# When y is scaled, copied and when the values load in an attention loop

**Profile.** How to read it: one execution, slowest core, us unless ns; L and a number is a source line. 1 busy time by engine, 2 the same in 40 slices (tenths; PEclk the granted TensorE clock), 3 DMA queues, 4 the chain that set the end, 5 groups by cost and what they waited for, 6 DMA issues and landing times.

```text
span 1275.3 us, 21892 instructions
## 1 busy us (share of the span) xinstructions
PE 1194.6 (94%) x6356; PEld 629.0 (49%) x6356; DVE 991.1 (78%) x1265; ACT 753.7 (59%) x924; POOL 273.4 (21%) x363
## 2 busy tenths in 40 slices
PE   6999889999999999989999995999999999998997
PEld 5777523333333333379767772333333333333985
DVE  4876368889888888877878663888888888888774
ACT  3434157777777777751343422777777777776322
POOL 3141222232131131111011321131131222121110
PEclk9999889999999999989999997999999999998999
DMA  6044824264263261121220448063363353411201
GB/s 258 11 166 165 131 75 58 61 117 53 64 117 49 68 109 41 34 69 34 67 69 1 165 130 174 1 112 49 74 106 51 77 94 57 84 35 34 68 34 67
DMA packets 43590, 102.98 MB, mean 81 GB/s; under 512 B 10304, under 2 KB 18624, under 8 KB 36800
## 3 DMA queue, kind: packets, MB, share of 16 engines
q1 hardware_dynamic: 43520, 102.14, 35.3%
HBM read 59.92 MB, written 25.43 MB: 67 GB/s over the span
## 4 chain that ended last, share of the span: by engine, by line
PE 43%; DVE 24%; DMA 15%; issue 10%; ACT 3%; SPq 2%; POOL 1%; DVEq 1%; ACTq 0%; POOLq 0%
DVE acc L1174 17%; PE pc L579 10%; DMA rden<-rden_scratch 7%; PE pd L505 6%; DMA den_scratch<-den 6%; PE pd L493 3%; PE pc L702 3%; PE pc L479 3%; PE pb L470 3%; ACT probs L837 2%; PE pb L702 2%; PE pd L702 2%; PE pb L524 2%; DVE acc L1169 2%; PE pc L524 2%
## 5 line engine op out<-in xcount | busy, mean ns | idle before, releaser
L1174 DVE TENSOR_TENSOR acc<-acc,probs 128x1024 f32<-128x1024 f32 (+2 forms) x528 | 561.0, 1063 | 80.2 <-POOL probs L925 24.3
L579 PE MATMUL pc<-probs,vb 128*64 128x512 f32 (+3 forms) x2560 | 527.9, 547 | 2.2 <-DMA vb<-slots 1.3
L925 POOL TENSOR_SCALAR_AFFINE_SELECT probs<-probs 128x256 f32<-128x256 f32 x256 | 187.5, 743 | 635.6 <-ACT probs L837 635.2
L579 PEld LDWEIGHTS pc<-probs,vb 128*64 128x64 f32 x2560 | 163.3, 138 | 266.6 <-issue 231.5
L837 ACT ACTIVATE probs<-pa 128x1024 f32<-128x1024 f32 (+2 forms) x208 | 179.8, 865 | 165.9 <-PE pa L566 140.1
L837 ACT ACTIVATE probs<-pb 128x1024 f32<-128x1024 f32 (+1 forms) x224 | 213.0, 951 | 44.4 <-DVE acc L1174 33.0
L837 ACT ACTIVATE probs<-pd 128x1024 f32<-128x1024 f32 (+2 forms) x208 | 184.7, 888 | 32.7 <-DVE acc L1174 24.6
L566 PEld LDWEIGHTS pa<-qs,ks 49*128 49x128 f32 x416 | 39.4, 186 | 152.7 <-ACT probs L837 97.5
L566 PE MATMUL pb<-qs,ks 49*128 49x512 f32 (+1 forms) x448 | 91.7, 403 | 21.6 <-ACT probs L837 21.6
L566 PE MATMUL pa<-qs,ks 49*128 49x512 f32 (+2 forms) x416 | 96.3, 459 | 12.7 <-DMA qs<-shift_scratch 9.7
L566 PE MATMUL pd<-qs,ks 49*128 49x512 f32 (+2 forms) x416 | 87.1, 414 | 14.0 <-ACT probs L837 10.8
(11 more groups left out here) (139 smaller groups left out, 1467.4 us busy)
## 6 DMA issues: line engine op xcount, KB each, us to landing
vb<-slots SPq DMA_DIRECT2D x16, 1024.0 KB, 11.3
rden<-rden_scratch SPq DMA_DIRECT2D x32, 512.0 KB, 6.1
qs<-qk_scratch SPq DMA_DIRECT2D x96, 128.0 KB
ks<-qk_scratch SPq DMA_DIRECT2D x96, 128.0 KB
qk_scratch<-q_parts SPq DMA_DIRECT2D x8, 1024.0 KB, 4.2
qk_scratch<-k_parts SPq DMA_DIRECT2D x8, 1024.0 KB, 4.2
x_sb<-in_x SPq DMA_DIRECT2D x8, 512.0 KB, 3.6
out<-x_sb SPq DMA_DIRECT2D x8, 512.0 KB, 3.0
```

What stands on the lines that cost most here:

```text
L579: last = mm(pc[h * LAT:(h + 1) * LAT, c % 2, off:], vb[par][:, j, h * LAT:(h + 1) * LAT], probs[u % NP_BUF][:, h, off:], start=u in FIRST, ...
L925: g.affine_select(out=tile, in_=tile, compare_op=ALU.is_ge, fill=0.0, base=0, pattern=[[0, 2], [1, P]], channel_multiplier=-1).then_inc(ma ...
L1174: v.tensor_tensor(a, a, probs[u % NP_BUF][:, :, off:], ALU.add).then_inc(summed, 1)
```

**Starting point.**

- time, median of 3 runs: 1274.04 us (1273.04 to 1278.92)
- profiled execution, its time: 1276.99 us
- profiled execution, its span: 1275.3 us
- PE busy: 1194.6 us (94%)
- DVE busy: 991.1 us (78%)
- ACT busy: 753.7 us (59%)
- granted TensorE clock, mean: 0.975
- chain that ended last: PE 43%; DVE 24%; DMA 15%; issue 10%
- of it, DMA rden<-rden_scratch: 7%
- of it, DMA den_scratch<-den: 6%
- one pair's turn, 396.10 to 445.30: 49.20 us: PE 47.44, DVE 41.88, ACT 36.83 busy, clock 0.97
- the turn ahead of it, 346.90 to 396.10: 49.20 us: PE 46.79, DVE 42.80, ACT 37.40 busy, clock 1.00

**Computes.**

```python
att = jnp.einsum('bthl,bshl->bhts', qc, k) * SCALE
att = jnp.where(causal[None, None], att, -jnp.inf)
att = jax.nn.softmax(att, axis=-1)
y = jnp.einsum('bhts,bshl->bthl', att, v).reshape(Bv, Tv, N_HEAD * LATENT)
return y @ Wo + bo
```

**Change tried.** The pair's first sums, the second `D` in ORDER, go from turn 29 to turn 32. EXPED is NP_BUF's value of 5 rather than 4, which makes a unit's wait for its exponential another number than its wait for the addition ahead of it (before, both were the same number). The two scalings of y follow units 30 and 33, not 23 and 26. The values of the pair after next load behind the reciprocals' transfers, not ahead of them. The copies of y follow the sixth unit behind a chunk's last one, not the fourth; for a pair's last chunk this is unit 6 of the next pair, not unit 4.

```diff
-    ORDER = ('0123', 'ffff0D123', 'ffffffff0123', 'ffffDffffffff0123')
+    ORDER = ('0123', 'ffff0D123', 'ffffffff0123', 'fffffffDfffff0123')
...
-    EXPED = RING + 1
+    EXPED = RING + 2
     GROUPS = NCH // 2
-    SCALE_AT = (LAST[2], LAST[2] + 3)
+    SCALE_AT = (30, 33)
...
-            def load_pair(b, p, par):
-
-                load_qk(b, p, par)
-                load_values(p, par)
-
...
                         with sp.If(pp < PAIRS // 2 - 1):
...
-                            load_pair(b, later, par)
+                            load_qk(b, later, par)
...
                         reciprocals(n)
+                        with sp.If(pp < PAIRS // 2 - 1):
+                            later = nc.s_assert_within(pp * 2 + (par + 2), 0, PAIRS - 1,
+                                                       skip_runtime_bounds_check_because="the last turn is left out")
+                            load_values(later, par)
...
                         for c in range(NCH - 1):
-                            if u == LAST[c] + 4:
+                            if u == LAST[c] + 6:
                                 y_copy(n, pp * 2 + par, c)
-                        if u == 4 and par == 0:
+                        if u == 6 and par == 0:
                             with act.If(pp > 0):
                                 y_copy(n0 - 1, the_pair_before(pp), NCH - 1)
-                        if u == 4 and par == 1:
+                        if u == 6 and par == 1:
                             y_copy(n0, pp * 2, NCH - 1)
```

**Effect.** Faster: a run takes 3.0% less time than it did.

The changed kernel takes 1237.67 us, the median of 4 runs (1235.38 to 1241.04), against 1273.54 us for the kernel before in the same comparison: a ratio of 0.9699, with a 95% interval of 0.9664 to 0.9734. It is 36 us faster, and the forecast range of 1250 to 1280 us lies wholly above it.

The account below looks back on a forecast made before the run. TensorE and VectorE were taken to share the limit, leading in turn. From 1274 us, minus 24 us for VectorE's ended waits and plus 13 us for TensorE's copy stalls gave 1263 us, range 1250 to 1280 us.

Parts of the forecast that it names:

- the gain: VectorE's additions start 1.8 us earlier and it stays fed; 1.7 us per pair comes through, 14 times: minus 24 us.
- the copy's stall: At the pair's start, y's copy behind unit 6 holds TensorE's unit 4 value product 0.9 us, 15 times: plus 13 us.
- The wait at the scaling: VectorE loses 25.7 us in 14 waits at y's first scaling; with scalings at units 30 and 33 it doesn't wait.
- TensorE and VectorE take turns in leading: In one 49.2 us pair turn, TensorE busy 47.4 us and VectorE 41.9 us share the limit, alternately leading.
- The values behind the chain make it 4 us earlier: In the load queue, values issued behind the denominators' and reciprocals' chain let that chain come some 4 us earlier.
- The later sums keep VectorE fed: Later second sums let unit 28 arrive sooner, so VectorE should stay fed; no separate size given.
- The differing counts cost nothing: In VectorE's queue, one more register operation per full block, 40 ns, runs ahead of time and costs nothing.
- The way to the slower side: Stalls at the pair's start lower TensorE's clock, 1.2 us more per pair; half the gain: 1293 us worst; slower 0.16.
- the case of half the turns: The fall of TensorE's clock at the pair's start comes in half of the turns: near 1283 us.

**Why the prediction was wrong.**

The main cause of the 36 us is that VectorE no longer waits for DMA. The kernel before stood 25.7 us at the scaling of y until the broadcast reciprocals landed, and 8.4 us at the reciprocal until the denominators came back; in the changed kernel the first is 0.0 us, and the reciprocals have 0.4 us of idle time, none of it put down to DMA. That the scalings' place is what does most of it is shown by the changed kernel with them back behind units 23 and 26: VectorE waits 37.4 us there and the time is 1292.0 us, 54 us more. The late scalings alone give 16 us (1258.7 us against 1274.6 us), as other waits then grow: at the reciprocal from 8.4 to 13.0 us, and for exponentials ahead of additions from 4.0 to 13.1 us. The rest needs the two other moves. On a chip where the kernel before took 1277.9 us, the changed kernel took 1252.7 us with the values' load put back ahead of the chain, and 1253.5 us with the sums put back at turn 29; by the ratios to the kernel before that is 12.5 and 13.5 us lost.

Two terms of the sum failed, about half each by the whole times: the gain, put at 24 us, which left out the wait at the reciprocal and gave the later sums no term, and the copy's stall, charged in full at 13 us. Point by point:

- **The wait at the scaling, and that moving the scaling removes it: right.** 25.7 us became 0.0, in the changed kernel and with the scalings late alone.
- **The gain, put at 1.7 us per turn and 24 us: too small.** I counted only the wait at the scaling. The wait at the reciprocal, 4.7 us in six turns, was put at nothing without a reason; the one turn that I read, from 404.27, happens to have none. Put back into the changed kernel at 0.87 us per turn, it made a turn 0.90 us longer. The later sums had no term of their own either, and are worth 0.80 us per turn. Together the two waits for DMA were 2.7 us per turn. The turn shortened by 2.61 us, 36.5 us in 14 turns.
- **The copy's stall: it came, its price was wrong.** TensorE was to stand 0.9 us per turn and stands 0.77 us, 14 times and not 15. I added it in full, 13 us. With the copies put back the stall is gone and a turn is 0.47 us shorter, 6.6 us in all, but the whole kernel takes 1236.3 us against 1237.7 us, which is no difference that the runs can tell, since the first turns of the rows took longer and the last reciprocals of each row waited. So the copies cost between nothing that shows and about 7 us.
- **"TensorE and VectorE take turns in leading": it does not give the prices that I took from it.** From it I charged a stall on TensorE in full, and such a stall gave back 0.47 of 0.77 us when it went. Single waits on VectorE counted nearly whole in the same kernel: 0.87 us at the reciprocal made a turn 0.90 us longer, 0.93 us of starving ahead of the later additions made it 0.80 us longer. For the kernel before it was not tested which engine leads. ScalarE waits there for both, in six turns 32.5 us for VectorE's additions and 29.9 us for TensorE's scores into pa; in the changed kernel these are 4.3 and 44.8 us. The busy share hid VectorE's part: its 86% of a turn (251.69 of 293.38 us) looks lighter than TensorE's 96%, but much of what was left was waits of its own.
- **"The values behind the chain make it 4 us earlier": wrong.** With only the values moved, in the pair's turn that I read the denominators' way back was issued 1.6 us earlier, the reciprocal ran at 422.84 against 422.72, and the time was 1279.2 us, slightly slower. VectorE reaches the reciprocal in the order of its program, and it was late itself. The values' load then follows the broadcast of the reciprocals, and where it does the way from the reciprocal to the scaling took 10.0 to 11.2 us, against 9.7 us where none followed. The move pays only when the scalings are late: VectorE comes to the reciprocal sooner then, its wait grew from 8.4 to 13.0 us with the scalings moved alone, and having the values behind is worth 1% (ratios of 0.9797 and 0.9699). The Trainium skill, in "DMA: Bandwidth & Descriptors", section "Queues, rings and completion order", says that descriptors are consumed in ring order on each DMA engine. The trace fits it: the way back was issued 10.7 us after the denominators' writes with the 1 MB of values ahead of them (409.62 to 420.35), and 8.5 us after with the values behind (410.23 to 418.75).
- **The later sums keep VectorE fed: right.** With them back at turn 29 it starved 0.93 us per turn, and the time rose by 1.1% of the time before (ratios of 0.9805 and 0.9699).
- **The differing counts cost nothing: not tested by itself.** The register operation more per full block is not there. In VectorE's queue the line ahead of each full block has 384 register operations in both kernels, and the line of the wait for the addition ahead went from 224 to 176, with 336 semaphore waits for 288.
- **The way to the slower side, a fall of TensorE's clock in many turns: it did not come in the changed kernel.** In the kernel before, the 11.7 us around a turn's start had a granted clock of 0.85 in three of 14 turns, the one from 404.27 that I read among them, and 1.00 in the others; in the changed kernel all 14 have 1.00. I took one disturbed turn for the rule. (By its own terms the case of half the turns is 1284 us, not 1283.) The falls are real, though: with the scalings moved alone, and with the values moved alone, they came in five of 14 turns. They are no large part of the gain: the turns with one took 49.0 to 49.3 us, those without 48.1 to 48.4 us (but for the second turn of each row, 51.2 and 50.9 us), so about 3 us in all.

The forecast of 1263 us lies 25 us too high. By the whole times, where the copies cost 1.4 us, about half of it is their stall (13 us forecast) and half the gain put too small (24 us forecast, 36 + 1.4 us measured); by the turns, where they cost 6.6 us, 6 us are the stall and 19 us the gain.

**What to carry to other kernels.**

When two engines both look full, compare the length of a turn with each one's busy time plus its own waits, over several turns, before pricing a stall: in the changed kernel a wait on VectorE counted nearly whole (0.87 us made 0.90 us), one on TensorE less (0.77 us made 0.47 us or nothing that showed). A round trip through DMA begins where the engine's program has the instruction that feeds it, so to end a wait at the far end move the consumer later; reordering the queue helped only once that was done (1279.2 us alone, where the kernel before took 1274.6 us), and a large load moved out of the way of one transfer can land in the way of the next. Waits in one chain hide each other: with the first removed the second grew from 8.4 to 13.0 us, and the moves together gave more (36 us) than the late scalings alone (16 us).

**What the runs showed that was not expected.**

VectorE's additions became a little faster with the schedule, 1063 to 1053 ns on average, while GpSimd's masks became slower, 743 to 886 ns; what links them was not tested. With the scalings late, the second one took 1.42 us rather than 1.22 us in all of six turns with the scalings moved alone, in four of six with the values ahead in the changed kernel, and in none of six in the changed kernel itself; why was not followed up. The loads' own time follows the order too: the values land 11.3 us after issue in the kernel before and 9.2 us in the changed one, with the same 1024 KB.
